# Two cross-attention and expert layers: batch 0 kept on chip, first weights loaded ahead, and an earlier wait for the key products

**Trace summary.** How to read it: one execution, slowest core, us unless ns; L and a number is a source line. 1 busy time by engine, 2 the same in 40 slices (tenths; PEclk the granted TensorE clock), 3 DMA queues, 4 the chain that set the end, 5 groups by cost and what they waited for, 6 DMA issues and landing times. The chain is left out here.

```text
span 1940.1 us, 27648 instructions
## 1 busy us (share of the span) xinstructions
PE 1739.8 (90%) x9014; PEld 1512.6 (78%) x9014; DVE 1152.2 (59%) x1761; ACT 862.8 (44%) x1393; POOL 789.2 (41%) x535
## 2 busy tenths in 40 slices
PE   7759999699989999966858999999869998999995
PEld 5547877599978999954637888888769997899995
DVE  2269996335428888843546555555433542888884
ACT  1233331223217999951233232323122322799994
POOL 0033432200245888840006353535220034688884
PEclk9979999799989999987989999999989999999998
DMA  8965541677873444438862313130067787244443
GB/s 273 298 216 172 190 166 66 211 269 251 253 261 68 80 77 80 85 44 287 245 191 89 121 38 124 37 115 27 22 224 265 249 260 253 66 77 81 84 78 44
DMA packets 196036, 292.76 MB, mean 151 GB/s; under 512 B 34978, under 2 KB 86818, under 8 KB 193570
## 3 DMA queue, kind: packets, MB, share of 16 engines
q1 hardware_dynamic: 125762, 200.81, 31.4%
q0 software_dynamic: 16480, 37.37, 10.6%
q10 hardware_dynamic: 53664, 52.97, 8.8%
HBM read 176.16 MB, written 115.45 MB: 150 GB/s over the span
## 5 line engine op out<-in xcount | busy, mean ns | idle before, releaser
L1701 POOL TENSOR_TENSOR m_gu_lo<-m_w_gu,m_gu_hi 128x704 fp32r<-128x704 f32 x164 | 286.9, 1750 | 345.2 <-ACT m_gu_hi L1432 344.8
L97 PE MATMUL m_gu_ps<-m_gu_hi,m_xT 128*128 128x352 f32 (+1 forms) x1136 | 382.4, 337 | 6.7 <-POOL m_gu_lo L1701 6.7
L98 PE MATMUL m_gu_ps<-m_gu_lo,m_xT 128*128 128x352 f32 (+1 forms) x1136 | 370.4, 326 | 0.0
L99 PE MATMUL m_gu_ps<-m_gu_hi,m_xT_lo 128*128 128x352 f32 (+1 forms) x1136 | 370.1, 326 | 0.0
L1432 ACT ACTIVATE m_gu_hi<-m_w_gu 128x704 fp32r (+1 forms) x328 | 259.0, 791 | 27.5 <-PE m_gu_ps L99 21.3
L1527 DVE TENSOR_TENSOR m_gu_lo<-m_w_gu,m_gu_hi 128x704 fp32r<-128x704 f32 x164 | 195.5, 1193 | 62.4 <-ACT m_gu_hi L1432 61.8
L97 PEld LDWEIGHTS m_gu_ps<-m_gu_hi,m_xT 128*128 128x128 f32 x1136 | 216.8, 191 | 13.0 <-issue 7.4
L98 PEld LDWEIGHTS m_gu_ps<-m_gu_lo,m_xT 128*128 128x128 f32 x1136 | 217.0, 191 | 5.5
L99 PEld LDWEIGHTS m_gu_ps<-m_gu_hi,m_xT_lo 128*128 128x128 f32 x1136 | 216.3, 190 | 0.0
L97 PE MATMUL m_y_ps<-m_d_hi,m_hT 128*128 128x512 f32 x426 | 168.9, 397 | 10.7 <-DVE m_hT_lo L1545 10.7
L98 PE MATMUL m_y_ps<-m_d_lo,m_hT 128*128 128x512 f32 x426 | 167.7, 394 | 0.0
(11 more groups left out here) (182 smaller groups left out, 3476.7 us busy)
## 6 DMA issues: line engine op xcount, KB each, us to landing
m_w_gu<-in_gu SPq DMA_DIRECT2D x18, 1408.0 KB, 7.6
m_src<-sorted_rows ACTq DMA_DIRECT2D x78, 256.0 KB, 3.5
v<-p_v_st SPq DMA_DIRECT2D x64, 256.0 KB, 4.2
a<-p_a_st ACTq DMA_DIRECT2D x64, 256.0 KB, 5.3
a_raw<-a SPq DMA_DIRECT2D x32, 512.0 KB, 6.3
v_raw<-v SPq DMA_DIRECT2D x32, 512.0 KB, 7.9
m_res<-x SPq DMA_DIRECT2D x64, 256.0 KB, 4.4
m_src<-xn ACTq DMA_DIRECT2D x60, 256.0 KB, 5.1
```

The lines of the kernel that those rows point to most:

```text
L97: pe.matmul(out, hi_w, hi_x, start=start, stop=False)
L98: pe.matmul(out, hi_w, lo_x, start=False, stop=False)
L99: return pe.matmul(out, lo_w, hi_x, start=False, stop=stop)
L1701: pool.tensor_tensor(gu_lo[:, c, :, 0:F], raw_gu(e, c), gu_hi[:, c, :, 0:F].bitcast(F32), ALU.subtract).then_inc(s_gulo[0], 1)
```

**Starting point.**

| | before |
|---|---|
| median of 3 runs | 1943.84 us (1941.49 to 1946.06) |
| the profiled execution | 1941.79 us, span 1940.1 us |
| TensorE busy | 1739.8 us, 90% |
| VectorE, ScalarE, GpSimd busy | 1152.2, 862.8, 789.2 us |
| moved by DMA | 292.76 MB, 151 GB/s over the span |

**Computes.**

```python
x = x + L0_xattn(layernorm(x), ctx, mask, Wq, Wk, Wv, Wo)      # 8 key/value heads
x = x + L0_ffn(layernorm(x))                                   # 8 experts, 2 per row, and a shared one
x = x + L1_xattn(layernorm(x), ctx, Wq, Wk, Wv, Wo, gq, gk)    # 16 heads, q and k with RMS norm
x = x + L1_ffn(layernorm(x))

# attention
scores = einsum('bqhd,bkhd->bhqk', q, k) * scale
out = einsum('bhqk,bkhd->bqhd', softmax(scores), v).reshape(B, Sq, H * D) @ Wo
# feed-forward
topk_p, topk_i = top_k(softmax(xf @ gate_w.T), 2)
h = silu(xf @ w1[e].T) * (xf @ w2[e].T)                        # F = 352, for the two chosen e
y = sum over chosen e of p_e * (h @ w3[e].T)
y = y + (silu(xf @ sw1.T) * (xf @ sw2.T)) @ sw3.T              # width 704, done as two experts
```

**Patch.** It has these parts:

- `kept`: in layer 0, `prep` copies `a` and `v` of batch 0 into the operand buffers of `attend` as well, and stores only batches 1 to 3 of `a` and of `v` to HBM; `attend` does not load batch 0.
- `load_group`: layer 1's context and the first group of its key and value weights are loaded at the end of layer 0's `feed_forward`; GpSimd there no longer waits for the last accumulation, and `prep` of layer 1 waits for it ahead of loading `x`.
- `ahead`: the gate weights and three of four chunks of the first expert's weights are loaded during `attend`; the first step then uses the chunks in the order 1, 2, 3, 0, and one SiLU is executed early.
- In the feed-forward the resets of the notes move from steps 16 to 18 to steps 4 to 6, the staging of rows, the reading of the notes and the row weights move one or two steps earlier, and the last expert's weights are loaded from ScalarE's queue in halves.
- In `prep` of layer 1 the key products of a group wait for the square roots of the group ahead (`s_root`) instead of its normalised keys (`s_k`).

```diff
+def load_group(sp, first, ctx_t, wk, wv, s_group):
+    cols = first[1].shape[2]
+    sp.dma_start(first[0][:], ctx_t.rearrange("(c p) n -> p c n", p=P)).then_inc(s_group[0], 16)
+    for to, of in zip(first[1:], (wk, wv)):
+        sp.dma_start(to[:], of.rearrange("(c p) n -> p c n", p=P)[:, :, 0:cols]).then_inc(s_group[1], 16)
...
-            load_kv(0, 0)
+            if not loaded:
+                load_group(sp, first, ctx_t, wk, wv, s_group)
...
-                    for b in range(B):
+                    if kept is not None:
+                        sp.dma_start(kept[1][S:P, (g * HG + heads.start) // 2], v_st[0:S, par, 0, heads.start + 1]
+                                     ).then_inc(s_vstored[par], 16)
+                    for b in STORED:
...
-                pe.wait_ge(s_k, GK * (g + 1))
+                if normed:
+                    after(pe, s_root, g)
+                else:
+                    pe.wait_ge(s_k, GK * (g + 1))
...
-                    act.activation(a_st[:, par, :, :, u * S:(u + 1) * S],
-                                   unit_ps[:, 1, :].rearrange("p (c b s) -> p c b s", c=KC, b=B),
+                    if kept is not None:
+                        h = g * HG + u
+                        act.activation(kept[0][:, :, h * S:(h + 1) * S], unit[:, :, 0], ACT.Copy)
+                    act.activation(a_st[:, par, :, STORED.start:, u * S:(u + 1) * S], unit[:, :, STORED.start:],
                                    ACT.Copy).then_inc(s_acopy, 1)
...
+                    if kept is not None and u % 2 == 0:
+                        dve.tensor_scalar(kept[1][0:S, (g * HG + u) // 2], unit_ps[0:S, 0, 0:D], maskcol[0:S, 0:1],
+                                          None, ALU.mult)
...
-            load_a(0)
             if normed:
+                load_a(0)
                 sp.wait_ge(s_wqlo[1], 2)
-            load_v(0)
+                load_v(0)
+            if kept:
+                for i in range(PARTS):
+                    sp.sem_inc(s_araw[i], 16)
+                    sp.sem_inc(s_vraw[i], 16)
+            ahead(sp)
...
-STAGE_AT = {RANK_STEP + 3: (3, 4, 5), RANK_STEP + 4: (6,), RANK_STEP + 5: (7, 8), RANK_STEP + 6: (9, 10),
-            RANK_STEP + 7: (11, 12), RANK_STEP + 8: (13, 14), RANK_STEP + 9: (15,)}
-RESET_STEP, NOTE_STEP = NT, RANK_STEP + 10
+STAGE_AT = {RANK_STEP + 2: (3, 4), RANK_STEP + 3: (5, 6, 7), RANK_STEP + 4: (8, 9), RANK_STEP + 5: (10, 11, 12),
+            RANK_STEP + 6: (13, 14), RANK_STEP + 7: (15,)}
+RESET_STEP = 4
+NOTES_AT = {RANK_STEP + 9: (0,), RANK_STEP + 10: (1, 2)}
...
+            if ahead is not None:
+                for i in range(2):
+                    sp.wait_ge(s_gulo[i], 2 * (NT + 2))
+                ahead(sp)
...
+            gate_high()
+            for c in START_ORDER[:3]:
+                gu_high(0, c)
             rows_copy(0)
             load_rows(2)
+            gu_high(0, START_ORDER[3])
             rows_copy(1)
             load_rows(3)
-            gate_high()
-            for c in range(KC):
-                gu_high(0, c)
+            act.activation(warm[:], gate_sb[:, 0, 0:1], ACT.Silu)
...
-                if n == STEP_E - 1:
+                if n == STEP_E - 3:
                     row_weights()
...
             for k in range(MAX_BLOCKS):
-                gu_low(k + 2)
                 if k == 3:
                     pool.wait_ge(s_weights, 1)
...
+                gu_low(k + 2)
                 if k >= 3:
                     add_rows(k - 3)
...
-            pool.wait_ge(s_add, 16 * MAX_BLOCKS)
+            if ahead is None:
+                pool.wait_ge(s_add, 16 * MAX_BLOCKS)
...
                     def early(sp):
+                        if layer == 1:
+                            sp.wait_ge(s_add[0], 16 * MAX_BLOCKS)
...
+                    def ahead(sp):
+                        sp.dma_start(gate_sb[:], w("gate_t").rearrange("(c p) e -> p c e", p=P)).then_inc(s_gatew, 16)
+                        sp.dma_start(raw[:], w("gu")[E][:, 1:KC]).then_inc(s_first, 16)
```

More of the change, by code:

```diff
@@ L99, in matmul3, with prep @@
     return pe.matmul(out, lo_w, hi_x, start=False, stop=stop)
-def prep(nc, tag, kv_heads, ctx_t, wk, wv, wq_t, wo, gq, gk, mask, a_d, v_d, early):
-    normed = gq is not None
+PREP_SIZE = 4 * CC * (BS + 2 * HG * DH)
+SBUF_END = 229344
+PREP_AT = SBUF_END - 4 * E * KC * 2 * F
+def load_group(sp, first, ctx_t, wk, wv, s_group):
[3 more added lines that the diff above has]
+        sp.dma_start(to[:], of.rearrange("(c p) n -> p c n", p=P)[:, :, 0:cols]).then_inc(s_group[1], 16)
+def prep(nc, tag, kv_heads, ctx_t, wk, wv, wq_t, wo, gq, gk, mask, a_d, v_d, early, gk_pair, first, s_group,
+         loaded, kept=None):
+    normed = mask is None
     rep = H // kv_heads
@@ L110, in prep @@
         sb, ps, sem = names(ctx, nc, tag)
-        ctx_sb = sb("ctx", [P, CC, BS])
-        wk_sb = sb("wk", [P, 2, CC, cols])
-        wv_sb = sb("wv", [P, 2, CC, cols])
+        ctx_sb = first[0]
+        wk_sb = [first[1], sb("wk", [P, CC, cols])]
+        wv_sb = [first[2], sb("wv", [P, CC, cols])]
         wq_sb = sb("wq", [P, 2, HG, D])
@@ L132, in prep @@
         unit_ps = ps("unit_ps", [P, 2, 1024])
-        s_ctx = sem("ctx")
-        s_small = sem("small")
-        s_wkv = [sem(f"wkv{i}") for i in range(2)]
+        s_ctx, s_small = s_group[0], s_group[2]
+        s_wkv = [s_group[1], sem("wkv1")]
         s_wqo = [sem(f"wqo{i}") for i in range(2)]
@@ L156, in prep @@
         STORES = 16 * B * 2
+        STORED = range(0 if kept is None else 1, B)
+        A_STORES = 16 * len(STORED) * 2
         wk_v = wk.rearrange("(c p) n -> p c n", p=P)
@@ L1085, in feed_forward @@
         before_r = sb("before_r", [P, NT + 1, E], F32R)
-        w_gu = sb("w_gu", [P, E, KC, 2 * F])
+        w_gu = ctx.enter_context(nc.sbuf_tensor(f"{tag}_w_gu", [P, E, KC, 2 * F], F32, side="right"))
         w_d = sb("w_d", [P, E, FC, D])
@@ L1141, in feed_forward @@
         s_spare = sem("spare")
-        s_add = sem("add")
-        s_rawgu = [sem(f"rawgu{c}") for c in range(KC)]
+        s_rawgu = sem("rawgu")
         s_rawd = sem("rawd")
-        s_gatew = sem("gatew")
         s_second = sem("second")
@@ L1184, in raw_gu @@
         def raw_gu(e, c):
+            if isinstance(e, int) and e == FIRST_SLOT and c > 0:
+                return raw[:, c - 1].rearrange("p (k n) -> p k n", k=2)
             if isinstance(e, int):
@@ L1230, in weights_loaded @@
             elif v == 2 and what == 0:
-                eng.wait_ge(s_experts, 48 * E)
+                eng.wait_ge(s_experts, 48 * E + 16)
             elif v == 0:
-                eng.wait_ge(s_rawgu[what], 16)
+                eng.wait_ge(s_rawgu if what == 0 else s_first, 16)
         @block.sync
@@ L1304, in step @@
                     sp.dma_start(row_tile(x_out, NT), row_tile(x_in, 0)).then_inc(s_spare, 16)
-                k = n - NOTE_STEP
-                if 0 <= k < 3:
+                for k in NOTES_AT.get(n, ()):
                     all_scattered(sp)
@@ L1342, in gate_up @@
                 width = F + GL if n < NT else F
-                if n == 0 and 0 in chunks:
+                if n == 0:
                     pe.wait_ge(s_gatelo, 1)
@@ L1346, in gate_up @@
                     if v is not None:
-                        pe.wait_ge(s_gulo[c % 2], 2 * v + c // 2 + 1)
+                        pe.wait_ge(s_gulo[c % 2], 2 * v + (START_ORDER.index(c) // 2 if n == 0 else c // 2) + 1)
+                    first, last = (START_ORDER[0], START_ORDER[-1]) if n == 0 else (0, KC - 1)
                     for k in range(2):
                         mm = matmul3(pe, gu_ps[:, n % 2, k, 0:width], xT[:, n % 2, c, :], xT_lo[:, n % 2, c, :],
-                                     gu_hi[:, c, k, 0:width], gu_lo[:, c, k, 0:width], c == 0, c == KC - 1)
+                                     gu_hi[:, c, k, 0:width], gu_lo[:, c, k, 0:width], c == first, c == last)
                     mm.then_inc(s_gu_used, 1)
@@ L1388, in _ @@
             transposes(1)
-            gate_up(0, range(KC))
+            gate_up(0, START_ORDER)
             for n in range(STEPS):
@@ L1420, in load_rows, with last_expert @@
                 act.dma_start(src[:, n % 2], rows).then_inc(s_src[n % 2], 16)
+            def last_expert(n):
+                late = n - RANK_STEP - 3
+                if late in (0, 1):
+                    half = slice(late * KC // 2, (late + 1) * KC // 2)
+                    act.wait_ge(s_blocks, 1)
+                    act.dma_start(w_gu[:, SECOND_SLOT, half], gu[SECOND_SLOT][:, half]).then_inc(s_experts, 16)
+                if late == 2:
+                    act.wait_ge(s_dlo, 2 * FC)
+                    load_down(act, SECOND_SLOT, s_experts, SECOND_SLOT)
             def gate_high():
@@ L1656, in _ @@
             gu_low(0, 3)
+            rows_low(0)
+            rows_low(1)
             product(0)
@@ L1698, in gu_low @@
                 e = expert(v)
-                for c in range(0, KC, 2):
```

(42 more changed lines are left out.)

115 lines of the change are left out of this document (55 added, 60 removed).

**After the run.** Run time went down by 2.7%.

| | before | after |
|---|---|---|
| median of 4 runs each | 1944.95 us (1941.49 to 1947.29) | 1893.03 us (1887.55 to 1896.43) |
| ratio | 1 | 0.9732, 95% interval 0.9703 to 0.976 |
| the profiled execution, its span | 1941.79 us, 1940.1 us | 1894.29 us, 1892.4 us |
| TensorE busy | 1739.8 us, 90% | 1738.1 us, 92% |
| moved by DMA | 292.76 MB | 285.41 MB |

What follows compares the result with a forecast made beforehand. TensorE is busy for 90% of the span, so only its idle time at stage borders can be won. Terms of 14, 13, 4, 8 and 4 us sum to 43 us: 1943.8 - 43 = 1901 us, range 1878 to 1922.

Steps and rivals of the forecast that it cites:

- the inner steps kept their pace: Whole kernel: the inner steps stay as they are; only TensorE's idle time at the borders of the stages can be won.
- Batch 0 kept on chip: First layer, preparation to attention: 4.2 MB fewer loads, 17 us at 243 GB/s, less remaining splits and longer copies; 14 us won.
- Reset and staging: Feed-forward of both layers: earlier resetting and staging before the scatter win 2 us each, 4 us.
- The end of the first layer: First layer's end to second preparation: last accumulation's wait (5 to 6 us) and load behind the barrier (about 8 us) gone; 13 us.
- Waiting for the square roots: Second preparation: the second group's products run under the four reciprocals of group 0; acts once, 4 us won.
- The start of the feed-forward: Feed-forward start: preloaded weights and early SiLU cut waits for rows (4.01 us) and table load (1.28 us); about 4 us per layer.
- The way to the other side: Both layers: SyncE, blocked on accumulations and notes, sends stores late and TensorE stalls for buffers; 1955 us; slower given 0.04.

**Why the prediction was right.**

The forecast was 1901 us, 43 us faster, with a range of 1878 to 1922 us; 51.9 us was measured, to 1893.03 us. Way and range held, and the argument too: the inner steps kept their pace (TensorE busy 1739.8 us and 1738.1 us), and the time came out of TensorE's waits at the borders of stages and ahead of single products. The main cause of the outcome is that five such waits got shorter, two of them with a stretch at half the clock behind them. Taking one part back at a time lengthened them, by the traces, by 14.2 us (first expert's weights loaded behind the barrier), 10.7 us (second layer's first group loaded behind it), 10.0 us (row weights after step 31), 8.05 us (key products behind the normalised keys) and 7.5 us (reset and staging at the old steps); these five sum to 50.4 us, where the medians differ by 51.9 and the two traces by 47.7 us. By the medians the same kernels were 16.0, 11.0, 11.1, 10.6 and 6.9 us slower than the changed one; against the kernel before, the intervals of the first two lie clear of the changed kernel's, those of the third and fourth touch it and that of the last overlaps it, so there the traces carry the reading. The early SiLU, the reading of the notes and the last expert's load from ScalarE's queue were not taken back alone. That the sum came out so near is luck: one term was far too high, and others were too low by about as much.

**Batch 0 kept on chip, counted as 14 us: wrong, 0.2 us between the traces before and after, and 5 us at most.** The step took the 26.4 us in which TensorE was idle between 75 and 150 us, and 4.2 MB at 243 GB/s, 17 us, as if the loads stood in the path. They hardly did: they ran beside the norm of the first rows. ScalarE, the first reader, waited 0.35 us for the first part of the operand, which was there when the high half of the rows was just done, and 2.10 us for the next. The idle time was the barrier (11.9 us from the last product to the next transposition before, 13.0 us after), the norm, the splits and the softmax of the first tile, none of which the change shortens. With the copies and stores taken back to the old way, the kernel took 1897.81 us, 4.8 us more, with an interval that overlaps the changed kernel's, and its first transposed probabilities came 1.0 us later than in the changed kernel's trace; over all traces with batch 0 kept and without it is 0.2 to 5 us. The split even became slower: once the operand is there early, GpSimd's subtraction runs beside VectorE's norm of the next rows and VectorE's subtractions, and the first score product comes 11.3 us after the first row transposition instead of 10.0, in every trace with batch 0 kept.

**Reset and staging, counted as 2 us in each layer, and the reading of the notes and the row weights, not counted: mis-sized, 10.6 us in the first layer and 9.8 us in the second.** The step gave no row for its 2 us, and the row weights had no term at all. Two queues carried the wait. ScalarE issues the load of the first sorted block ahead of a SiLU, and in the first layer stood there for 11.8 us for the end of the scatter before the change, 3.2 us after; with the reset and the staging back at their old steps the wait was 10.1 us and the kernel took 1899.9 us. And VectorE computed six small row-weight operations between the result of step 31 and the low half of the hidden rows of step 32, while GpSimd subtracted; with those put back alone the kernel took 1904.11 us, 11 us more. TensorE waited 3.1 us for them in each layer, before and with them put back, and behind the wait its granted clock fell to 0.5, 1.2 GHz, for 6.8 us before and 3.4 us with them put back: of the 6.3 us that this place took longer before, half was the wait and half the slower products. The rows were to be had: the chain of the kernel before shows the row weights (1.21 and 1.57 us), then that low half and then TensorE, all in a row.

**The end of the first layer, counted as 13 us: right.** 26.3 us idle became 13.8 us, 12.5 us less. With the loads behind the barrier and the wait for the last accumulation back, 24.5 us and 1903.98 us were measured. 7.9 us are the load, as counted; what is left for the wait for the last accumulation is 3 to 5 us by difference, not 5 to 6.

**Waiting for the square roots, counted as 4 us, once: the mechanism was right, the size half.** Two products of 3.62 us each moved under four reciprocals, so 7.2 us were at hand, and no row spoke for halving them. The rows read for it were of the last group, whose key products start without a wait; the second group's waited 9.91 us. The preparation became 6.7 us shorter from before to after, and with this wait alone put back it was 8.05 us longer, the kernel 1903.62 us. TensorE's idle time ahead of the second group's key products went from 9.91 to 1.30 us, the products themselves ran at a granted clock of 1.00 instead of 0.59 with the wait put back (3.69 against 6.05 us), and later groups start their key products without a wait in either kernel, as forecast.

**The start of the feed-forward, counted as 4 us per layer: mechanism right, size low.** It was 7.3 and 5.4 us. The step counted the row load as well, but that stays (4.01 us before, 3.51 us after). The table load was counted rightly: from the last gate product to the first hidden transposition it took 1.62 us before and 0.2 us after, 1.4 us less in each layer. Nearly all of the rest, 5.6 and 3.9 us, was won between the row transposition and the first gate product, and the weights bring it. With only these loads put back the time from the first row transposition to the first hidden transposition rose from 10.82 to 17.82 us and from 10.52 to 17.67 us, and the kernel to 1908.99 us; that is more than the gain, because without them the new order of ScalarE's work and the three chunks in one transfer cost time.

**The way to the other side, SyncE held by accumulations and notes so that stores come late: not seen in that form.** What came late after the change were residual rows, because SyncE is held by the ring of staged tiles: VectorE waits 7.2 and 7.1 us for them. That leaves 5.7 us above a pace without a stall in the first layer's steps 26 to 32, still less than the 10.0 us of before.

**What to carry to other kernels.**

Idle time of the busiest engine at a border is no measure of what a shorter transfer there is worth: follow the first instruction behind the border back through its own chain and see whether the transfer ended last. A wait for the end of a far-off job is often paid in another engine's queue, by an instruction that only stands behind the one that waits; a small operation moved to where its engine is free can be worth more than megabytes taken off the queues. A wait of TensorE is not priced by its length alone: look at the granted clock behind it. When an operand comes early, see which engines will now start at the same time.

**What the runs showed of the hardware.**

VectorE and GpSimd held each other up for whole operations. The same row-weight operation (128x39, two inputs in SBUF) took 1.28 us when GpSimd's subtraction was running and 0.22 us when it was not, and the stretched one ended 0.06 us after the subtraction; a row norm (128x512, one input tile) took 2.56 us beside GpSimd's subtraction and 0.55 us without, and ended 0.28 us after it. The other way round, GpSimd's second subtraction of 128x1024 took 3.35 us and its first 2.35 us, with batch 0 loaded again: the second began while VectorE was at a subtraction of its own. That the two share a port pair which one holds for a whole instruction while the other blocks is what the Trainium skill says in "SBUF — State Buffer", section "Who interferes with whom". The traces agree in the times at which the stretched operations end, shortly after the other engine's; no run here took GpSimd's operation away at the same place, so for the first attention's border the cost of this, 2.8 us by these rows (2.56 against 0.55 us, and two low halves in 4.50 against 1.22 and 2.53 us), is argued from the rows and not measured by itself.

After a wait of TensorE its granted clock was at half, 1.2 GHz instead of 2.4, for some time. Behind the 3.11 us wait for the low half of step 32 it was 0.5 for 3.4 us, behind the 3.12 us wait at the same place before the change for 6.8 us, and without a wait it stayed at 1.00; the down products took 0.43 us from start to start instead of 0.23. Behind the 9.91 us wait for the normalised keys sixteen key products took 6.05 us at a mean of 0.59 instead of 3.69 us at 1.00.

Single executions of one kernel spread over 9 us (1887.55 to 1896.43 us), so differences of less than 5 us between medians of four are read here from the traces, stage by stage.
